# Chunks of 24 rows and parts of four tiles in an eight-core recommendation tower

## What was changed

Chunks have 16, 16, eight times 24, 16 and 16 rows, so matmuls of eight chunks have 384 columns. Layers 1 and 2 of a chunk are five parts of four tiles; 12 tiles of 20 are split. Layer 2 of a chunk starts behind its own layer 1, with the last two parts of the layer 2 before it and layer 0 of the next chunk between the two; in chunk 0 nothing is between them. `xh` holds two chunks, not three, `pair0` one, not two, with wider tiles. The last part's lows are VectorE's, not the first's. A 24-row chunk takes eight lookups, a 16-row one five: 84 in all, not 80. The loads of the split weights are staged elsewhere, and the reductions and `xk2` are placed by the new order.

```diff
-CHUNKS = 16
-CHUNK_ROWS = [ROWS // CHUNKS] * CHUNKS
+CHUNK_ROWS = [16, 16] + [24] * 8 + [16, 16]
+CHUNKS = len(CHUNK_ROWS)
 ROW0 = [sum(CHUNK_ROWS[:c]) for c in range(CHUNKS)]
...
-GT = 5
+GT = 4
 PARTS = TK // GT
 
-SPLIT = [4, 3, 3, 3]
+SPLIT = [3, 2, 2, 3, 2]
...
-AHEAD = 3
-FILLS = PARTS * GT // 2
-SLOTS = AHEAD * PARTS
+FILLS = TK // 2
+SLOTS = 2 * PARTS
+
+HELD = 2
+HELD_LAST = 3
...
-UNDER_WAY = [LOOKUPS, 2, 2]
-GATHER_EACH = 16
+CHUNK_LOOKUPS = [-(-FIELDS // (P // rows)) for rows in CHUNK_ROWS]
+N_LOOKUPS = sum(CHUNK_LOOKUPS)
+LOOKUP0 = [sum(CHUNK_LOOKUPS[:c]) for c in range(CHUNKS)]
+AGAIN_ROWS = JT * T0 - 1
+GATHER_FIRST = CHUNK_LOOKUPS[0] + CHUNK_LOOKUPS[1]
+
+UNDER_WAY = 2
+GATHER_EACH = 24
+GATHERS_AFTER = {(1, 0): 1, (1, 2): 1, (2, 0): 1, (2, 2): 1, (2, 3): 4}
...
+def held_from(c):
+
+    return PARTS - (HELD_LAST if c == CHUNKS - 2 else HELD)
+
+
 def sequence():
 
-    order = [Group(0, 0, part) for part in range(len(PARTS0))]
+    def layer0(c):
+        return [Group(0, c, part) for part in range(len(PARTS0))] if c < CHUNKS else []
+
+    def layer2(c, parts):
+        return [Group(2, c, part) for part in parts]
+
+    order = layer0(0)
     for c in range(CHUNKS):
         order += [Group(1, c, part) for part in range(PARTS)]
-        after = [Group(0, c + 1, part) for part in range(len(PARTS0))] if c + 1 < CHUNKS else []
-        if c in (1, 2):
-            order += [Group(2, c - 1, part) for part in range(2)] + after + [Group(2, c - 1, part) for part in range(2, PARTS)]
+        held = held_from(c) if c < CHUNKS - 1 else PARTS
+        if c == 0:
+            order += layer2(0, range(held)) + layer0(1) + layer2(0, range(held, PARTS))
         else:
-            order += after + [Group(2, c - 1, part) for part in range(PARTS if c else 0)]
-    return order + [Group(2, CHUNKS - 1, part) for part in range(PARTS)]
+            order += layer2(c - 1, range(held_from(c - 1), PARTS)) if c > 1 else []
+            order += layer0(c + 1) + layer2(c, range(held))
+    return order
...
-    return part == 0
+    return part == PARTS - 1
+
+
+def high_slot(g):
+
+    return g.part if g.layer == 1 else (g.part + 2) % PARTS
...
-        pair0 = sb("pair0", [P, 2, T0, W])
-        x0_three = sb("x0_three", [P, 2, W])
-        xh = sb("xh", [P, SLOTS, GT, W])
-        prod = sb("prod", [P, PRODS, GT, W])
-        high = sb("high", [P, HIGHS, MAX_SPLIT + 1, W], F32R)
-        low = sb("low", [P, LOWS, MAX_SPLIT, W], F32R)
-        direct01 = sb("direct01", [P, 2, W])
-        direct2 = sb("direct2", [P, 2, W])
+        pair0 = sb("pair0", [P, T0 * WMAX])
+        x0_three = sb("x0_three", [P, 2, WMAX])
+        xh = sb("xh", [P, SLOTS, GT * WMAX])
+        prod = sb("prod", [P, PRODS, GT, WMAX])
+        high = sb("high", [P, HIGHS, MAX_SPLIT, WMAX], F32R)
+        low = sb("low", [P, LOWS, MAX_SPLIT, WMAX], F32R)
...
+                if c == 1:
+
+                    sp.wait_ge(s_wlow, 1)
+                else:
+
+                    sp.wait_ge(s_prod, last_of(0, c - 1) + 1)
+                if c > 2:
+                    sp.wait_ge(s_x0ps, c - 2)
...
+            def load_xh(c, part):
+
+                slot, w = xh_slot(c, part), WIDTH[c]
...
+                    sp.wait_ge(s_prod, INDEX[Group(2, c - 2, part)] + 1)
                 for lo, t, field, many in halves(part):
-                    sp.dma_start(xh[lo:lo + HALF, slot, t:t + many, :],
-                                 bass.AP(x0_rows, x0_at(c, field), [[0, HALF], [1, many * W]])
+                    sp.dma_start(xh[lo:lo + HALF, slot, t * w:(t + many) * w],
+                                 bass.AP(x0_rows, x0_at(c, field), [[0, HALF], [1, many * w]])
...
-                if at < N_LOOKUPS and (s < GATHER_EACH or s % (2 * PARTS) < LOOKUPS):
-                    look_up(at)
-                    at += 1
+                g = GROUPS[SUBS[s]]
+                for _ in range(1 if s < GATHER_EACH else GATHERS_AFTER.get((g.layer, g.part), 0)):
+                    if at < N_LOOKUPS:
+                        look_up(at)
+                        at += 1
...
-                    if c and n == min(last_of(1, c) + LAG + 2, first_of(2, c) - 1):
+                    if n == first_of(2, c) - 1:
                         activate1(c)
-                    if n == min(last_of(2, c) + LAG + 2, len(GROUPS) - 1):
+                    if n == min(last_of(2, c) + LAG + 2, len(GROUPS) - (3 if c < CHUNKS - 1 else 1)):
...
+            for n, g in enumerate(GROUPS):
+
+                mine = n and GROUPS[n - 1].layer and is_dves(GROUPS[n - 1].part)
+                ahead = GROUPS[n - 1] == Group(1, g.chunk, PARTS - 1) and g == Group(2, g.chunk, 0)
+                if mine and ahead:
+                    lows(n - 1)
                 multiply(n)
-                if n and GROUPS[n - 1].layer and is_dves(GROUPS[n - 1].part):
+                if mine and not ahead:
                     lows(n - 1)
+                if n == len(GROUPS) - 1:
+                    lows(n)
                 if n == last_of(0, 0):
...
+            lagging = []
             for n, g in enumerate(GROUPS):
-                if n == first_of(2, CHUNKS - 1):
-                    for late in range(n - LAG, n):
-                        sum_lows(late)
-                    mlp_dense()
+                if n and n == first_of(2, g.chunk):
+                    while lagging and lagging[0] <= last_of(1, g.chunk):
+                        sum_lows(lagging.pop(0))
+                    if g.chunk == CHUNKS - 1:
+                        mlp_dense()
                 if n > last_of(0, 0):
                     sum_main(n)
-                if n >= LAG and not first_of(2, CHUNKS - 1) <= n < first_of(2, CHUNKS - 1) + LAG:
-                    sum_lows(n - LAG)
-            for late in range(len(GROUPS) - LAG, len(GROUPS)):
+
+                while lagging and (lagging[0] <= n - LAG or lagging[0] == n - 1 == last_of(1, GROUPS[n - 1].chunk)):
+                    sum_lows(lagging.pop(0))
+                if g.layer:
+                    lagging.append(n)
```

More of the change, by code:

```diff
@@ L28 @@
 ROWS = 256
-CHUNKS = 16
-CHUNK_ROWS = [ROWS // CHUNKS] * CHUNKS
+CHUNK_ROWS = [16, 16] + [24] * 8 + [16, 16]
+CHUNKS = len(CHUNK_ROWS)
 ROW0 = [sum(CHUNK_ROWS[:c]) for c in range(CHUNKS)]
+WIDTH = [rows * D for rows in CHUNK_ROWS]
+WMAX = max(WIDTH)
 RW = CHUNK_ROWS[0]
-W = RW * D
+W = WIDTH[0]
 JT = 3
@@ L63 @@
 LOWS = 5
-AHEAD = 3
-FILLS = PARTS * GT // 2
-SLOTS = AHEAD * PARTS
+FILLS = TK // 2
+SLOTS = 2 * PARTS
+HELD = 2
+HELD_LAST = 3
 LAG = 2
+STACKED_SLOTS = sorted({PARTS - 1, (PARTS - 1 + 2) % PARTS})
 STEP = P // RW
 LOOKUPS = -(-FIELDS // STEP)
[L71 to L74, removed]
-UNDER_WAY = [LOOKUPS, 2, 2]
-GATHER_EACH = 16
+CHUNK_LOOKUPS = [-(-FIELDS // (P // rows)) for rows in CHUNK_ROWS]
[6 more added lines that the diff above has]
+GATHERS_AFTER = {(1, 0): 1, (1, 2): 1, (2, 0): 1, (2, 2): 1, (2, 3): 4}
 WARM = 24
@@ L84, in lookups @@
 def lookups(c):
-    return [(f0, min(STEP, FIELDS - f0)) for f0 in range(0, FIELDS, STEP)]
+    step = P // CHUNK_ROWS[c]
+    return [(f0, min(step, FIELDS - f0)) for f0 in range(0, FIELDS, step)]
 SEL0 = STEP * LOOKUPS
@@ L134, in is_dves, with slot_user_before, chunk_of @@
 def is_dves(part):
-    return part == 0
+    return part == PARTS - 1
+def high_slot(g):
+    return g.part if g.layer == 1 else (g.part + 2) % PARTS
+def slot_user_before(n):
+    users = [m for m in SUBS if m < n and high_slot(GROUPS[m]) == high_slot(GROUPS[n])]
+    return users[-1] if users else None
+def chunk_of(lookup):
+    return max(c for c in range(CHUNKS) if LOOKUP0[c] <= lookup)
 def subs_until(n):
@@ L182, in sem @@
             return ctx.enter_context(nc.semaphore(name))
-        x0_rows = nc.dram_tensor("x0_rows", (CHUNKS * XROWS * W,), F32, kind="Internal")
+        x0_rows = nc.dram_tensor("x0_rows", (XROWS * sum(WIDTH),), F32, kind="Internal")
         w0_sb = sb("w0_sb", [P, T0, S])
@@ L206, in build @@
         top_at = (CHUNKS * PARTS) % SLOTS
-        top = [xh[:, top_at + i].rearrange("p t w -> p (t w)") for i in range(3)]
+        top = [xh[:, top_at + i] for i in range(3)]
         wt1_sb = top[0][:, 0:2 * H1].rearrange("p (k m) -> p k m", m=H1)
@@ L226, in build, with stage, stage_loads, stage_and @@
         PIECES = 2
-        stage = [xh[:, 2 * PARTS + 2 * i:2 * PARTS + 2 * (i + 1)].rearrange("p n t w -> p (n t w)")[:, 0:SPLITS * S]
-                 .rearrange("p (t s) -> p t s", s=S) for i in range(PIECES)]
-        placed = xh[:, PARTS]
+        TAIL = GT * (WMAX - W) // S
+        TAILS = SPLITS // TAIL
+        def stage(i, lo, hi):
+            if i == 0:
+                return pair0[:, lo * S:hi * S]
+            slot = lo // TAIL
+            return xh[:, slot, GT * W + (lo - slot * TAIL) * S:GT * W + (hi - slot * TAIL) * S]
+        def stage_loads(i):
+            step = SPLITS // 2 if i == 0 else TAIL
+            return [(lo, min(lo + step, SPLITS - 1)) for lo in range(0, SPLITS - 1, step)]
```

(144 more changed lines are left out.)

61 lines of the change are left out of this document (31 added, 30 removed).

## The program it belongs to

```python
e = stack([tbl_f[ids[:, f]] for f in range(39)], axis=1)           # (2048, 39, 16)
x0 = xk = e
for idx, (W, b) in enumerate([(w0, b0), (w1, b1), (w2, b2)]):      # (39, 39 | 64 | 64, 128)
    z = relu(einsum('bhd,bkd,hks->bsd', x0, xk, W) + b[None, :, None])
    if idx != 2: xk = z[:, :64]; direct.append(z[:, 64:])
    else:        direct.append(z)
z = sum(concatenate(direct, axis=1), axis=-1)                      # (2048, 256)
h = concatenate([z, dense_ctx], axis=1)                            # (2048, 272)
y = relu(relu(h @ W_top1 + b_top1) @ W_top2 + b_top2) @ W_top3     # (2048, 1)
```

## Baseline

| | before |
|---|---|
| time, median of 3 runs (lowest to highest) | 348.1 us (346.75 to 349.46) |
| profiled execution, its time / span of its slowest core | 346.4 us / 344.6 us |
| spans of the eight cores | 338.6 to 344.6 us |
| granted TensorE clock, by core | 0.975 to 0.995 |
| busy: TensorE, its weight loads, VectorE, ScalarE, GpSimd | 325.3, 296.3, 279.2, 193.9, 268.7 us |
| moved by DMA | 60.37 MB, mean 175 GB/s |
| product of a part, VectorE L695, 128x1280 | 1.48 us each |
| low of four tiles, VectorE L721, 128x1024 | 1.49 us each |
| highs, ScalarE L593 | 0.84 us each, 85.8 us idle before them, 80.7 of it for a product |
| lookups, GpSimd L461 | 80, 1.08 us each |

### Profiler output for the unedited kernel

One profiled execution on the slowest core, in us unless ns is written; L12 is line 12 of the kernel. 1 busy time (PEld: TensorE's weight loads), 2 busy tenths in 40 slices (PEclk: granted clock), 3 DMA queues, 4 the chain that ended last, 5 costly groups with the idle time before them and its releaser, 6 DMA issues.

```text
span 344.6 us, 6014 instructions; the slowest of 8 cores (338.6 to 344.6 us)
## 1 busy us (share of the span) xinstructions
PE 325.3 (94%) x2058; PEld 296.3 (86%) x2058; DVE 279.2 (81%) x242; ACT 193.9 (56%) x317; POOL 268.7 (78%) x184
## 2 busy tenths in 40 slices
PE   8478769998999999999999999999999999999997
PEld 8377759987789999998989899999999999999895
DVE  1255659698899897979898989989899899999740
ACT  5147454554457473828484756657474647474533
POOL 5543939999988999898999999898987656668560
PEclk9969998999999999999999999999999999999999
DMA  5567995859999999999999899988999999630000
GB/s 112 160 162 156 231 201 117 194 99 224 206 229 200 228 192 242 188 216 212 248 209 233 206 233 202 218 175 175 215 228 221 177 216 210 156 115 0 2 0 0
DMA packets 37196, 60.37 MB, mean 175 GB/s; under 512 B 21421, under 2 KB 26457, under 8 KB 37166
## 3 DMA queue, kind: packets, MB, share of 16 engines
q1 hardware_dynamic: 34430, 59.31, 77.5%
q0 software_dynamic: 2560, 0.66, 2.2%
q10 hardware_dynamic: 176, 0.02, 0.1%
HBM read 59.00 MB, written 0.97 MB: 174 GB/s over the span
## 4 chain that ended last, share of the span: by engine, by line
PE 76%; DMA 3%; issue 2%; ACT 2%; DVE 2%; SPq 1%; DVEq 0%; ACTq 0%
PE z_xk L764 13%; PE z_xk L771 13%; PE z L764 12%; PE z L753 11%; PE z L771 11%; PE z L786 6%; PE z_xk L786 6%; DMA x_three<-x_rows 3%; DVE prod L695 2%; PE z_xk L869 1%; SPq L421 1%; ACT high L593 1%; PE z L790 0%; PE z_xk L790 0%; ACT xk L538 0%
## 5 line engine op out<-in xcount | busy, mean ns | idle before, releaser
L488 POOL TENSOR_TENSOR low<-prod,high 128x768 fp32r<-128x768 f32 x96 | 180.9, 1899 | 29.4 <-ACT high L593 26.9
L593 ACT ACTIVATE high<-prod 128x768 fp32r<-128x768 f32 (+2 forms) x128 | 106.1, 843 | 85.8 <-DVE prod L695 80.7
L461 POOL DMA_INDIRECT emb<-in_table_dram,rows_sb x80 | 86.6, 1083 | 33.0 <-issue 11.4
L695 DVE TENSOR_TENSOR prod<-xh,xk 128x1280 f32<-128x1280 f32 x64 | 93.3, 1478 | 13.2 <-ACT xk L538 8.3
L695 DVE TENSOR_TENSOR prod<-xh,z_xk 128x1280 f32<-128x1280 f32 x64 | 93.3, 1479 | 9.7 <-POOL low L488 7.5
L764 PE MATMUL z<-prod,w_whole 128*128 128x256 f32 x224 | 60.1, 385 | 3.8 <-ACT direct L538 2.4
L771 PE MATMUL z<-high,w_high 128*128 128x256 f32 x192 | 60.2, 343 | 0.4 <-ACT high L593 0.4
L771 PE MATMUL z_xk<-high,w_high 128*128 128x256 f32 x192 | 58.8, 337 | 0.0
L764 PE MATMUL z_xk<-prod,w_whole 128*128 128x256 f32 x224 | 58.8, 378 | 0.0
L753 PE MATMUL z<-prod,w_sb 117*128 117x256 f32 (+1 forms) x224 | 54.7, 384 | 1.9 <-DVE prod L695 1.9
L721 DVE TENSOR_TENSOR low<-prod,high 128x1024 fp32r<-128x1024 f32 x32 | 47.7, 1490 | 3.4 <-ACT high L593 2.3
(11 more groups left out here) (85 smaller groups left out, 284.8 us busy)
## 6 DMA issues: line engine op xcount, KB each, us to landing
xh<-x_rows SPq DMA_DIRECT2D x105, 320.0 KB
pair<-x_rows SPq DMA_DIRECT2D x45, 273.0 KB
xh<-x_rows SPq DMA_DIRECT2D x15, 256.0 KB
x_three<-x_rows SPq DMA_DIRECT2D x45, 39.0 KB
emb<-in_table_dram,rows_sb POOLq DMA_INDIRECT x80, 4.1
xh<-in_W_top_dram SPq DMA_DIRECT2D x2, 512.0 KB, 4.2
xh<-x_rows SPq DMA_DIRECT2D x15, 64.0 KB
xh<-in_w_dram SPq DMA_DIRECT2D x2, 448.0 KB
```

Of the source, the lines that this page charges most:

```text
L461: pool.indirect_dma_start(emb[:, at, :], None, table, bass.IndirectOffsetOnAxis(ap=rows_sb[:, at:at + 1], axis=0)).then_inc(s_gather[at // ...
L488: pool.tensor_tensor(low_sub(s), prod_sub(s), high_sub(s).bitcast(F32), ALU.subtract).then_inc(s_low, 1)
L593: act.activation(high_sub(s)[:, 0:both, :], prod_sub(s)[:, 0:both, :], ACT.Copy).then_inc(s_high, 1)
L695: dve.tensor_tensor(prod_tiles(n), one, other.unsqueeze(1).broadcast_to([rows, many, W]), ALU.mult).then_inc(s_prod, 1)
```

## On the chip

Change in run time: +16.8%.

| | before | after |
|---|---|---|
| time, median of 4 runs each | 347.8 us | 407.1 us (405.6 to 408.1) |
| ratio, 95% interval | | 1.168 (1.162 to 1.175) |
| profiled execution, its time / span of the slowest core | 346.4 / 344.6 us | 405.6 / 403.8 us |

The kernel is 59 us slower. (Of the later kernels some had a run slowed by a lower clock on a die, which moves their medians by less than 1 us, but of the one with VectorE's low from PSUM three of four runs were slowed, so its time is that of the fourth.)

What follows compares the result with a forecast made beforehand. TensorE was taken to bound the kernel where the change acts. Likeliest: 348 - 1 (TensorE) + 6 (GpSimd) + 3 (first layer 2) - 1 (last low) = 355, shaded to 354 us; range 343 to 362.

Steps and rivals of the forecast that it cites:

- transfers two chunks ahead just suffice: Loads of a chunk: issued two chunks ahead and not three, they just suffice, at a DMA share of 0.96 already.
- TensorE, 26.8 us for a chunk of 24 rows, net gain 1 us: Matmuls: 23 fp32 and 70 fp32r take 26.8 us per 24 rows; all chunks 287 us against 288.
- GpSimd, 27.3 us for such a chunk and so over TensorE's, +6 us in all: Lows 18.1 us and eight lookups 9.2 per 24-row chunk, 27.3 against 26.8; half the excess of 11 + 3 us counted.
- the excess forecast for the first two chunks: GpSimd in each of the first two chunks: eight lows and ten lookups, 23.8 us against 18.2.
- its old 16.51 us: VectorE's busy time in a steady 18.15 us, one chunk of 16 rows, before the change.
- The first layer 2 straight behind its layer 1, +3: First layer 2, nothing between it and its layer 1: low, relu and product leave about 4 us idle, +3 us.
- the last low on VectorE, -1: End of the kernel: the last low is shorter on VectorE, -1 us.

## Review

### Why the prediction had the sign right and the size wrong

It forecast 354 us (343 to 362), slower; measured are 407.1 us, 59 more than before and not 6.

The main cause is a wait for lookups, not any engine's work. The change issues a chunk's last lookups only about one chunk ahead of its layer 0, behind lows of GpSimd; SyncE's store waits for them, and the chunk's loads stand behind that store in SyncE's one list. Loads, products and lows then release the next lookups: a loop of 35 us in the turn that was read, 32.0 us a chunk on the mean, where TensorE needs 27. With the lookups made all the same but their wait cut, first from chunk 4 on and then everywhere, the kernel took 385.8 and 376.8 us: about 30 of the 59 us. With the lookups merely made earlier, and the whole result computed, it took 390.1.

The step that failed is in how the forecast was added up: it took the work of TensorE and GpSimd, a small sum for the start, and for all other waiting the sentence that transfers two chunks ahead just suffice. It had no term for when lookups land and what stands behind them (some 30 us), none for two engines that hold each other up (14 us), and nothing for the transfers (part of the last 15 us). That it named the right sign is luck: the cause that it gave for it, GpSimd's work, is not what made the kernel slower. The parts hold for the order in which the runs took the causes away.

- *TensorE, 26.8 us for a chunk of 24 rows, net gain 1 us.* Right. With the wait for late lookups cut and VectorE's low reading one operand from PSUM, a chunk took 27.0 us as long as TensorE set the pace, against 27.2 for 24 rows before. Wider matmuls save little here.
- *GpSimd, 27.3 us for such a chunk and so over TensorE's, +6 us in all.* The 27.3 us were right and the +6 has no run behind it. In that same kernel (362.7 us) GpSimd's period was 27.3 us, with no wait, and TensorE's rose above 27.0 only in the last two of five chunks: 0.5 us in all. In the changed kernel it bounds nothing: it stood idle for 83.6 us before its lows, for highs. Of the excess forecast for the first two chunks no run shows a size; in the fastest kernel, 358.6 us, TensorE waits 3.9 us for GpSimd's lows before row 80 of the core's 256, where chunk 4 starts. What counted in GpSimd was when its lookups are issued and what waits for them.
- *VectorE.* It stands in the prediction with its old 16.51 us and has no term of its own. Its low has both operands in SBUF, as GpSimd's lows have, and stands still while those run: 3.47 us on the mean once the lookups' wait is gone, 0.95 with one operand from PSUM. Before the change a larger low, 128x1024, took 1.49 us at another place in the order. GpSimd loses as well: its lookups took 1.10 us on the mean over five chunks, and 0.95 with VectorE's operand from PSUM. That made the chunk 28.9 us. Taking one operand from PSUM brought 376.8 to 362.7 us: 14 us. The Trainium skill, "SBUF - State Buffer", section "Who interferes with whom", has this rule: a VectorE instruction with two SBUF inputs contends with a GpSimd one that reads SBUF, and the loser blocks fully; by that rule, the trace agrees (0.95 and 3.68 us). The products, one input of which is in PSUM, kept their 1.75 us.
- *The first layer 2 straight behind its layer 1, +3; the last low on VectorE, -1.* Not tested apart. VectorE's gap at the first layer 2 is 6.5 us, where about 4 idle us were expected; the stretch behind row 224 is 1.6 us shorter, in line with the -1.
- *Transfers two chunks ahead just suffice.* Only nearly. With the wait for lookups cut and VectorE's low from PSUM 15 us were left, lost before layer 0 of row 80 (it starts at 136.0 us against 117.2, at a granted clock up to there of 0.90 against 0.96): `pair0` of chunk 2 lay behind 3/5 of its `xh` in the queue, and VectorE waited 12.9 us for it. Issued first, it brought row 80 forward by 9.8 us, but the time by 4 only (358.6 us): the DMA share was then 1.00 and the chunks took 28.6 us. The cause of the last 11 us stays open. In that kernel's trace VectorE waits before row 80 for 13.8 us for `pair0` and for 7.1 us in chunk 0 for the output of layer 1; so transfers with one `pair0` and two chunks of `xh` and the order of chunk 0 are the candidates, and no run took either away.

### What to carry over

Where an engine's work feeds another's loads, take the time from its last issue to the first use round the whole loop, and compare it with the period; busy shares do not show it. Count the gaps of an engine too: GpSimd with 126.68 us of work in 135.50 was full, as 8.6 us lay in the gaps ahead of its lookups. A long wait on one engine (here ScalarE's 53 us for `x_three`) may only be where a loop passes: with that copy alone moved the kernel took 406.6 us against 407.1. When an operation moves to another place in the order, look which operation of the neighbour now runs beside it.

### What the runs showed of the hardware

- A subtraction of 128x768 on VectorE took 0.95 us alone and 3.68 beside a pair of GpSimd's subtractions, ending 0.82 us after the pair. GpSimd's own subtractions took 1.84 us with it and without, but its next lookup, beside the end of VectorE's subtraction, took 1.50 us and not 0.96.
- Four lookups made in 5 us (178.67 to 183.70) had landed 4.9 us behind the end of the last; over all 84 of the changed kernel it was 3.7 to 5.1 us from issue to landing, 4.6 in the median.
- An fp32r matmul of 384 columns took 0.174 us from start to start at full clock (six in 1.04 to 1.05), one of 256 columns 0.117: 14 and 10 ns over the 160 and 107 ns that the columns take at 2.4 GHz.
